# Wider streams for three products, and fourteen unused products in the last stage of a convolution and attention kernel

## The chip, the cores and the metric

The kernel runs on one core of one Trainium2 chip. The metric is the device time of one execution in microseconds (us). TensorE (PE; its weight loads are PEld), VectorE (DVE), ScalarE (ACT), GpSimd (POOL) and SyncE (SP, which issues the DMAs) run their own instruction streams and meet at semaphores. All data is float32. One matrix product of the program shows as two records on TensorE, a transpose as one.

## The reference

```python
x = x + conv3x3_grouped(group_norm(x)) + bias        # 32 images of 16x16 tokens, 128 channels
t = layer_norm(tokens(x))
q, k, v = split(layer_norm(t, g, b) @ w_qkv)           # 8 heads of 16 channels
attn1 = softmax(q @ k_landmark.T)                      # 64 landmarks of 4 tokens each
attn2 = softmax(q_landmark @ k_landmark.T)
attn3 = softmax(q_landmark @ k.T)
z = attn2.T / scale
for _ in range(6):
    az = attn2 @ z
    z = 0.25 * z @ (13*I - az @ (15*I - az @ (7*I - az)))
out = attn1 @ z @ (attn3 @ v) + conv33(v)
t2 = tokens(x) + layer_norm(tokens(x)) * omega + out @ w_out + b_out
n = layer_norm(t2)
features = decode(n)                                   # four nibbles and one value of each token
h = features
for i in range(7):                                     # a 40-wide net, relu but for the last
    h = h @ W[i].T + b[i]
result = t2 + n + one_hot(round(h), where two channels of n pass 0.5)
```

## The kernel before

The work has three stages. The first (to about 322 us) does the convolution, the norms, the projections and the two small softmaxes for sixteen units of two images each. The second (to about 353 us) is the convolution of v. The third, which the change touches, runs the six steps of the inverse and the output of each unit.

The third stage is a list of bodies, each with 28 slots. A body takes two units at a time, `un` 0 and 1, through six steps: slots 0 and 1 of step k hold `first_product`, slots 2 and 3 `second_product`, which go through `four_tiles` (line 1188, tiles `quad<-st` and `quad<-dt,s`; four 64x64 quarters of the array work at once). Slots 2 to 4 begin the next units (`transpose_a`, tile `quad<-ident,a_cur`). `z_w` (line 1204, tile `quad<-st,a_cur`) closes a pair of units at slots 0 and 1 of the following body; it uses two of the four quarters at once, and DVE's `keep_z_w` puts its result into `wblk`.

Into the same slots tables of due times (`STEADY`, `LAST`, `BEFORE_LAST`) put the output of the pair that a body has finished, one or two bodies later. On TensorE these are `sim1` (L1266), `by_landmark` (L1274, transposes that wait for ACT's exponentials `e`), `attn1_w` (L1285, `bank<-wblk,e1t`: a 128x128 load of `e1t`, then 34 columns of `wblk`), `o_by_channel` (L1294, transposes), `out_project` (L1300), `features` (L1310, transposes), six layers of the net (`layer`, L1324: 512 columns each) and `results` (L1334, `bank<-fwl,hb`: a 128x128 load of `hb`, then 32 columns). There are eight pairs of units, so eight bodies with a state, and two more with output alone; in the ninth body, here called the last stage, nothing of the six steps is left, and TensorE waits for the others between the outputs of the last pairs. Each engine works through its own list in order, so an instruction that stands ahead of another on TensorE delays it.

Of the kernel before, what the change touches and what calls it, by code (L numbers as in the profile page):

```python
# [17 lines left out]
P = 128  # L18
# [3 lines left out]
UT = 2 * TOK // P  # L22
# [4 lines left out]
HEADS, D, LM = 8, 16, 64  # L27
PAIRS = HEADS // 2
# [5 lines left out]
SG = LM + D  # L34
# [20 lines left out]
def apart(eng, passed, *waits):  # L55

    values = [(sem, value if isinstance(value, int) else eng.to_reg(value)) for sem, value in waits]
    eng.wait_ge(passed, 1)
    for sem, value in values:
        eng.wait_ge(sem, value)  # L60
# [32 lines left out]
def build(nc, x, conv_w, conv_b, ln_g, ln_b, w_qkv, w_out, b_out, res_k, omega, ffn_w, ffn_b, out):  # L93
# [13 lines left out]
    with ctx:  # L107
        def sb(name, shape, stack=ctx):
            return stack.enter_context(nc.sbuf_tensor(name, shape, F32))
# [4 lines left out]
        def sems(name, n):  # L114
            return [sem(f"{name}{i}") for i in range(n)]
# [6 lines left out]
        y_all = sb("y_all", [P, NU * UT, C])  # L122
# [3 lines left out]
        ident = sb("ident", [P, P])  # L126
# [11 lines left out]
        fwl = sb("fwl", [P, 2])  # L138
# [259 lines left out]
        with nc.Block() as block:  # L398
# [587 lines left out]
        a_cur = sb("a_cur", [P, 2, PU, LM])  # L986
        a_t = sb("a_t", [P, 2, PU, LM])
        s2 = sb("s2", [P, 2, PU, LM])
        st = sb("st", [P, 2, PU, SG])
# [4 lines left out]
        wblk = sb("wblk", [P, 2, PU, 2 * D + 2])  # L994
# [32 lines left out]
        s_wb = sems("wblk_ready", 2)  # L1027
# [45 lines left out]
        GROUPS = NU // 2  # L1073
        SLOTS = 4 * (ITERS + 1)
# [10 lines left out]
        ps_p = bank[0:4]  # L1085
        ps_a, ps_f = bank[4:6], bank[6:8]
        pair_bank = [(*ps_f, *ps_a), (*ps_a, *ps_f)]
        ps_w = [(ps_f[0], ps_a[0]), (ps_a[0], ps_a[1])]
# [8 lines left out]
            "copy_o": (7, 22), "project": (9, 23), "add_y": (10, 24), "rstd": (11, 25), "norm": (12, 26),  # L1097
            "add_norm": 27, "decode": 28, "features": 29, "net": (30, 31, 32, 33, 34, 35), "results": 36, "finish": 36,
        }
        BEFORE_LAST = {"net": (34, 36, 38, 40, 41, 42), "results": 43, "finish": 43}  # L1100

        def due(body, slot, table, *index):

            def at(g):
                t = ({GROUPS - 1: LAST, GROUPS - 2: BEFORE_LAST}.get(g, STEADY)).get(table, STEADY[table])
                for i in index:
                    t = t[i]
                return t

            found = [g for g in range(GROUPS) if (g + 1) * SLOTS + at(g) == body * SLOTS + slot]  # L1110
            assert len(found) < 2
            return found[0] if found else None
# [5 lines left out]
        def bodies(eng, body):  # L1118

            for b in range(GROUPS + 2):  # L1120
                body(b)
# [7 lines left out]
        with nc.Block() as block:  # L1129
# [51 lines left out]
            def _(eng):  # L1181
# [17 lines left out]
                def z_w(body, un):  # L1199
                    apart(eng, s_z, (s_w[un], body * 2 * ITERS))  # L1200
                    for i in range(PU):
                        for r in head_rows:
                            c0 = i % PAIRS * WIDE
                            ins = eng.matmul(ps_p[2 * un + i // PAIRS][r, c0 + LM:c0 + SG], a_cur[r, un, i, :],
                                             st[r, un, i, LM:SG], start=True, stop=True, skip_group_check=True)
                    ins.then_inc(s_zw[un], 1)

                def transpose_a(body, un):
# [62 lines left out]
                def by_landmark(g, un, p):  # L1271
                    nth(eng, s_e1[un], g, PAIRS, p)
                    for t in range(UT):
                        ins = eng.transpose(pair_bank[un][p][:, t * P:(t + 1) * P], e1[:, p, t * P:(t + 1) * P],  # L1274
                                            ident[:, :])
                    ins.then_inc(s_t1[un], 1)

                def attn1_w(g, un, j):
                    if j == 0:
                        eng.wait_ge(s_t1c[un], g * PAIRS + PAIRS)  # L1280
                        eng.wait_ge(s_wb[un], g + 1)
                    for t in range(2):
                        for p in range(PAIRS):
                            c0 = (t * PAIRS + p) * LM
                            ins = eng.matmul(ps_w[un][j][:, c0:c0 + 2 * D + 2],  # L1285
                                             e1t[:, p, (2 * j + t) * P:(2 * j + t + 1) * P],
                                             wblk[:, un, j * PAIRS + p, :], start=True, stop=True,
                                             skip_group_check=True)
                    ins.then_inc(s_o[un], 1)

                def o_by_channel(g, un):
                    eng.wait_ge(s_or[un], g + 1)
                    for t in range(UT):
                        ins = eng.transpose(ps_o[un][:, t * P:(t + 1) * P], o_t[:, un, t, :], ident[:, :])  # L1294
                    ins.then_inc(s_ot[un], 1)

                def out_project(g, un):
                    eng.wait_ge(s_oc[un], g + 1)
                    for t in range(UT):
                        ins = eng.matmul(ps_pr[un][:, t * C:(t + 1) * C], o_c[:, un, t * P:(t + 1) * P], wo[:, :],  # L1300
                                         start=True, stop=True, skip_group_check=True)
                    ins.then_inc(s_pr[un], 1)
# [11 lines left out]
                def layer(g, n):  # L1314

                    src = ft if n == 0 else (ha, hb)[(n - 1) % 2]
                    for un in range(2):
                        if n == 0:
                            eng.wait_ge(s_ftc[un], g + 1)
                        else:  # L1320
                            eng.wait_ge(s_hc[un], (LAYERS - 1) * g + n)
                        for hh in range(2):
                            r, c = head_rows[hh], head_rows[hh ^ un]
                            ins = eng.matmul(ps_f[un][c, :], fw0[r, :] if n == 0 else fwm[r, n - 1, :], src[r, un, :],  # L1324
                                             start=True, stop=True, skip_group_check=True)
                        ins.then_inc(s_h[un], 1)

                def results(g):
                    src = (ha, hb)[(LAYERS - 2) % 2]
                    for un in range(2):  # L1330
                        eng.wait_ge(s_hc[un], (LAYERS - 1) * (g + 1))
                        for t in range(UT):
                            c0 = (un * UT + t) * 2 * D
                            ins = eng.matmul(ps_f[0][:, c0:c0 + 2 * D], src[:, un, t * P:(t + 1) * P],  # L1334
                                             fwl[:, :].rearrange("p (o i) -> p o i", o=1).broadcast_to([P, D, 2]),
                                             start=True, stop=True, skip_group_check=True)
                    ins.then_inc(s_hl, 1)

                def output(body, slot):
                    for un in range(2):  # L1340
                        if (g := due(body, slot, "project", un)) is not None:
                            out_project(g, un)
                        if (g := due(body, slot, "by_channel", un)) is not None:
                            o_by_channel(g, un)
                    if (g := due(body, slot, "results")) is not None:
                        results(g)
                    for un in range(2):
                        for j in range(2):
                            if (g := due(body, slot, "attn_w", un, j)) is not None:
                                attn1_w(g, un, j)  # L1350
                    for n in range(LAYERS - 1):
                        if (g := due(body, slot, "net", n)) is not None:
                            layer(g, n)
                    for un in range(2):
                        for p in range(PAIRS):
                            if (g := due(body, slot, "by_landmark", un, p)) is not None:
                                by_landmark(g, un, p)
                    if (g := due(body, slot, "features")) is not None:
                        features(g)
                    for un in range(2):  # L1360
                        for half in range(2):
                            if (g := due(body, slot, "sim", un, half)) is not None:
                                sim1(g, un, half)

                def body(b):
                    for slot in range(SLOTS):
                        newton(b, slot)
                        output(b, slot)

                bodies(eng, body)  # L1370

# [403 lines left out]
```

## Time and profile before

| what | us |
|---|---|
| median of three runs | 954.67 (950.75 to 955.61) |
| the profiled execution | 954.1 |
| its span, first to last instruction | 952.4 |
| TensorE busy, of the span | 788.7 (83%) |
| VectorE busy | 592.8 (62%) |
| ScalarE busy | 481.3 (51%) |
| GpSimd busy | 369.8 (39%) |
| mean granted TensorE clock | 0.863 |

The granted clock is 1.00 at 2.4 GHz and 0.50 at 1.2 GHz, and takes these two levels alone. A mean of 0.85 over a stretch says that 2 x (1 - 0.85) = 30% of it ran at the lower level. In the tables of stretches, "PE busy" is the time in which a matmul of TensorE was under way and the number in brackets counts its records.

### The profile page before, as it was taken

How to read it: one execution, taken by the hardware profiler on the slowest of the kernel's cores; microseconds unless marked ns; L12 is line 12 of the kernel's file. 1: busy time of each engine (PE TensorE's matmuls, PEld its weight loads, DVE VectorE, ACT ScalarE, POOL GpSimd, SP SyncE). 2: the span in 40 equal slices, each digit the busy share in tenths (PEclk: the TensorE clock that was granted, in tenths of full speed). 3: DMA queues.
4: the chain of work that ended last, by engine and by line, in shares of the span. 5: the costliest groups of instructions: out<-in, count | busy, mean ns of one | idle time of the engine just before them, and what ended most of it. 6: DMA issues, size and time to landing. Idle time of an engine off the chain costs nothing. (4 is left out here: it accounts for less than half of the span.)

```text
span 952.4 us, 30932 instructions
## 1 busy us (share of the span) xinstructions
PE 788.7 (83%) x12618; PEld 584.8 (61%) x12618; DVE 592.8 (62%) x2065; ACT 481.3 (51%) x1353; POOL 369.8 (39%) x781
## 2 busy tenths in 40 slices
PE   3279999999997986685997998997988998988746
PEld 2146666666655536575776777866867867767432
DVE  3057878787877224556767757756766578676320
ACT  1037777777776214443546355364464465552503
POOL 1035454645453003324534444435443445444230
PEclk9689999999999797877988879798797699897757
DMA  4421212121211003112122122122122122221000
GB/s 136 114 80 57 79 51 84 47 80 56 66 37 45 12 20 90 45 52 55 28 61 53 49 71 65 51 52 66 38 56 63 45 55 57 47 55 32 23 1 22
DMA packets 58949, 52.28 MB, mean 55 GB/s; under 512 B 9144, under 2 KB 50616, under 8 KB 58808
## 3 DMA queue, kind: packets, MB, share of 16 engines
q1 hardware_dynamic: 58808, 50.31, 18.7%
q8 instruction: 100, 1.64, 0.7%
q14 instruction: 41, 0.34, 0.1%
HBM read 19.62 MB, written 15.21 MB: 37 GB/s over the span
## 5 line engine op out<-in xcount | busy, mean ns | idle before, releaser
L1188 PE MATMUL quad<-dt,s 64*64 64x80 f32 x3072 | 93.6, 270 | 15.5 <-DVE dt L1512 10.6
L1675 POOL TENSOR_TENSOR et<-st,less 128x64 f32<-128x64 f32 x96 | 30.7, 320 | 188.0 <-DMA sx<-st 187.6
L1188 PEld LDWEIGHTS quad<-dt,s 64*64 64x64 f32 x3072 | 80.6, 163 | 35.7 <-issue 33.8
L1188 PE MATMUL quad<-st 64*64 64x80 f32 x3072 | 81.3, 249 | 10.2 <-DVE st L1525 5.8
L1188 PEld LDWEIGHTS quad<-st 64*64 64x64 f32 x3072 | 69.7, 146 | 25.0 <-issue 22.1
L491 PE MATMUL bank<-pad,wconv 64*64 64x256 f32 x1152 | 79.8, 400 | 3.3 <-ACT xc L840 3.2
L1274 PE MATMUL bank<-ident,e 128*128 128x128 f32 x256 | 49.9, 336 | 36.5 <-ACT e L1421 36.4
L1285 PE MATMUL bank<-wblk,e1t 128*128 128x34 f32 x512 | 76.4, 315 | 1.4 <-ACT e1t L1429 1.4
L1285 PEld LDWEIGHTS bank<-wblk,e1t 128*128 128x128 f32 x512 | 73.5, 231 | 4.2 <-ACT e1t L1429 2.2
L1511 DVE SCALAR_TENSOR_TENSOR dt<-sx,quad 128x256 f32<-128x256 f32 x96 | 40.2, 419 | 54.1 <-DMA sx<-st 48.6
L1390 ACT ACTIVATE s<-quad 128x256 f32<-128x256 f32 x96 | 36.9, 385 | 59.2 <-PE quad L1188 59.1
L1393 ACT ACTIVATE s<-quad 128x256 f32<-128x256 f32 x96 | 36.9, 385 | 54.4 <-DVE dt L1506 54.4
L879 ACT ACTIVATE e<-quad,nm 128x256 f32<-128x256 f32 x128 | 60.8, 475 | 0.0
L1274 PEld LDWEIGHTS bank<-ident,e 128*128 128x128 f32 x256 | 33.7, 166 | 44.0 <-ACT e L1421 41.9
L491 PEld LDWEIGHTS bank<-pad,wconv 64*64 64x64 f32 x1152 | 39.7, 137 | 31.9 <-issue 20.7
L877 ACT ACTIVATE e<-quad,nm 128x64 f32<-128x64 f32 x128 | 40.0, 312 | 27.4 <-DVE nm L738 26.2
L1546 DVE TENSOR_REDUCE mx<-bank 128x8 f32<-128x512 f32 x64 | 43.9, 687 | 14.2 <-PE bank L1266 13.9
L1525 DVE SCALAR_TENSOR_TENSOR st<-quad,et 64x64 f32<-64x64 f32 x192 | 42.7, 222 | 15.1 <-ACT st L1398 9.1
L1710 POOL TENSOR_SCALAR xn<-t,bmv,brs 128x128 f32<-128x128 f32 x64 | 50.7, 804 | 0.0
L544 PE MATMUL quad<-ksb,qblk 32*128 32x320 f32 x256 | 44.9, 495 | 6.7 <-ACT e L879 5.3
L1421 ACT ACTIVATE e<-e 128x512 f32<-128x512 f32 x64 | 39.0, 626 | 19.3 <-DVE e L1552 19.1
L737 DVE TENSOR_REDUCE nm<-quad 128x2 f32<-128x512 f32 x64 | 43.5, 679 | 8.0 <-PE quad L544 7.9
(212 smaller groups left out, 1872.6 us busy)
## 6 DMA issues: line engine op xcount, KB each, us to landing
sx<-st SPq DMA_DIRECT2D x192, 80.0 KB, 2.1
xs<-in_x SPq DMA_DIRECT2D x32, 256.0 KB, 3.4
q_dram<-qsb SPq DMA_DIRECT2D x16, 256.0 KB, 2.0
a_dram<-a_st SPq DMA_DIRECT2D x16, 256.0 KB, 3.3
b_a<-a_dram SPq DMA_DIRECT2D x16, 256.0 KB, 2.9
b_q<-q_dram SPq DMA_DIRECT2D x16, 256.0 KB, 3.3
out<-fin SPq DMA_DIRECT2D x8, 512.0 KB, 4.2
band<-toep SPq DMA_DIRECT2D x8, 288.0 KB, 3.4
```

The lines of the kernel that those rows point to most:

```text
L491: ins = eng.matmul(out_bank[c, 0:TOK], wconv[r, tap, r], pad[r, par, img, dy:dy + SIDE, dx:dx + SIDE], start=(tap == 0), stop=(tap == KS * ...
L544: ins = eng.matmul(quad[:, p, 0:TOK + LM], qblk[r, par, img, :, :].rearrange("p h m -> p (h m)"), ksb[r, par, img, :], start=True, stop=True)
L737: eng.tensor_reduce(nm3[:, of], quad[:, two, 0:TOK], AX.X, ALU.max, negate=True)
L877: eng.activation(e2[:, par, n, :], quad[:, p, TOK:TOK + LM], ACT.Exp, bias=nm2[:, n:n + 1], accum_out=r2[:, par, n:n + 1])
L879: eng.activation(e3[:, img, p, :], quad[:, p, 0:TOK], ACT.Exp, bias=nm3[:, n:n + 1], accum_out=r3[:, par, n:n + 1]).then_inc(s_exp, 1)
L1188: ins = eng.matmul(ps_p[2 * un + crossed][c, cols(i)], lhs(r, crossed * PAIRS + i), rhs(r, crossed * PAIRS + i), start=True, stop=True, sk ...
L1274: ins = eng.transpose(pair_bank[un][p][:, t * P:(t + 1) * P], e1[:, p, t * P:(t + 1) * P], ident[:, :])
L1285: ins = eng.matmul(ps_w[un][j][:, c0:c0 + 2 * D + 2], e1t[:, p, (2 * j + t) * P:(2 * j + t + 1) * P], wblk[:, un, j * PAIRS + p, :], start ...
L1511: eng.scalar_tensor_tensor(dt[:, un, cross, r], sx[:, un, :, r], 3.0, src[:, :, r], ALU.mult, ALU.add)
L1525: ins = eng.scalar_tensor_tensor(st[home, un, cross, LM:SG], tracked(ps_p[2 * un + 1])[home], 0.25, et[away, un, cross, :], ALU.mult, ALU.add)
L1546: eng.tensor_reduce(mx1[:, p, :], src, AX.X, ALU.max).then_inc(s_mx[un], 1)
L1710: ins = eng.tensor_scalar(xn[:, un, t, :], t2[:, un, t, :], bmv[:, un, t, 0:1], brs[:, un, t:t + 1], ALU.subtract, ALU.mult)
```

## The change

`z_w` streams all 80 columns of a state (64 of which nothing reads) where it streamed the 16 that are used. `attn1_w` streams its 34 columns three times over, as 102 columns, into an area that the following product of the bank overwrites; the last product of a bank keeps its 34. `results` streams its two columns 64 times instead of 16. So these three have the same number of products and loads as before. New is `keep_active`, which issues products of `ident` with 512 columns of `y_all` into banks that nothing reads afterwards, at seven slots of the last stage, fourteen in all, and waits once on `wblk`.

```diff
+        ACTIVE = {2: 2, 4: 1, 12: 1, 16: 2, 19: 1, 20: 1, 23: 6}
...
-                            ins = eng.matmul(ps_p[2 * un + i // PAIRS][r, c0 + LM:c0 + SG], a_cur[r, un, i, :],
-                                             st[r, un, i, LM:SG], start=True, stop=True, skip_group_check=True)
+                            ins = eng.matmul(ps_p[2 * un + i // PAIRS][r, c0:c0 + SG], a_cur[r, un, i, :],
+                                             st[r, un, i, :], start=True, stop=True, skip_group_check=True)
...
-                            ins = eng.matmul(ps_w[un][j][:, c0:c0 + 2 * D + 2],
+                            copies = 1 if (t, p) == (1, PAIRS - 1) else 3
+                            cols = wblk.shape[3]
+                            ins = eng.matmul(ps_w[un][j][:, c0:c0 + copies * cols].rearrange("p (o c) -> p o c", c=cols),
                                              e1t[:, p, (2 * j + t) * P:(2 * j + t + 1) * P],
-                                             wblk[:, un, j * PAIRS + p, :], start=True, stop=True,
+                                             wblk[:, un, j * PAIRS + p, :].rearrange("p (o c) -> p o c", o=1)
+                                             .broadcast_to([P, copies, cols]), start=True, stop=True,
                                              skip_group_check=True)
...
-                            ins = eng.matmul(ps_f[0][:, c0:c0 + 2 * D], src[:, un, t * P:(t + 1) * P],
-                                             fwl[:, :].rearrange("p (o i) -> p o i", o=1).broadcast_to([P, D, 2]),
+                            ins = eng.matmul(ps_f[0][:, c0:c0 + P], src[:, un, t * P:(t + 1) * P],
+                                             fwl[:, :].rearrange("p (o i) -> p o i", o=1).broadcast_to([P, LM, 2]),
...
+                def keep_active(times):
+
+                    if times:
+                        eng.wait_ge(s_wb[0], GROUPS)
+                        eng.wait_ge(s_wb[1], GROUPS)
+                    for i in range(times):
+                        eng.matmul(ps_p[i % 4][:, :], ident[:, :],
+                                   y_all[:, 0:UT, :].rearrange("p t c -> p (t c)"), start=True, stop=True,
+                                   skip_group_check=True)
+
                 def body(b):
                     for slot in range(SLOTS):
                         newton(b, slot)
                         output(b, slot)
+                        keep_active(ACTIVE.get(b * SLOTS + slot - GROUPS * SLOTS, 0))
```

TensorE's list from the last `sim1` to the first layer of the last net stands so before the change (one row is a run of like products; a product counts once here):

```order
L1266 MATMUL bank<-klblk,b_q 128x128 x8
L1274 MATMUL bank<-ident,e 128x128 x8
L1285 MATMUL bank<-wblk,e1t 128x34 x16
L1294 MATMUL bank<-ident,o_t 128x128 x4
L1300 MATMUL bank<-wo,o_c 128x128 x4
L1310 MATMUL bank<-ident,feat 128x128 x8
L1324 MATMUL bank<-ft,fw 64x512 x4
```

In the changed kernel the same piece of TensorE's list, behind the last `sim1`, where line 1375 is `keep_active`, is:

```order
L1375 MATMUL quad<-y_all,ident 128x512 x2
L1275 MATMUL bank<-ident,e 128x128 x8
L1375 MATMUL quad<-y_all,ident 128x512
L1288 MATMUL bank<-wblk,e1t 128x102 x7
L1288 MATMUL bank<-wblk,e1t 128x34
L1288 MATMUL bank<-wblk,e1t 128x102 x7
L1288 MATMUL bank<-wblk,e1t 128x34
L1375 MATMUL quad<-y_all,ident 128x512
L1298 MATMUL bank<-ident,o_t 128x128 x4
L1300 MATMUL bank<-wo,o_c 128x128 x4
L1375 MATMUL quad<-y_all,ident 128x512 x6
L1314 MATMUL bank<-ident,feat 128x128 x8
```

Unused products stand at four places of this piece, six of them ahead of the last `features`. The other four stand earlier in the last stage: two behind an earlier `sim1`, one ahead of the `features` of the pair before, one between its layers. The order of all else is kept.

## Rows read from the trace of the kernel before

**Rows 1.** Cores: span and mean granted clock.
```profile
core 0: 952.4 us, clock 0.863
```

**Rows 2.** Sum of six stretches, from one `z_w` to the next, 466.63 to 862.48.
```profile
sum 395.85, PE 350.93 PEld 289.73 DVE 274.24 ACT 209.98 POOL 176.12; mean PE 58.49 PEld 48.29 DVE 45.71 ACT 35.00 POOL 29.35
```

**Rows 3.** Stretches, TensorE alone: length, PE busy (records), granted clock, DMA share, GB/s.
```profile
681.00:684.00 3.00, 3.00 (x29) 1.00 0.59 152
684.20:687.20 3.00, 3.00 (x42) 0.50 0.15 53
...
486.00:512.00 26.00, 23.14 (x567) 1.00 0.20 51
513.50:523.70 10.20, 6.60 (x132) 0.67 0.20 49
...
841.20:844.50 3.30, 3.30 (x70) 0.50 0.00 0
...
462.30:465.60 3.30, 3.27 (x65) 0.50 0.00 0
```

**Rows 4.** Pieces of bodies: length, busy PE, PEld, DVE, ACT, POOL, clock, DMA.
```profile
600.02:604.37 4.35, 4.35 (x90) 3.84 (x89) 3.43 (x14) 2.13 (x4) 1.82 (x3) 1.00 0.00 0
734.43:742.17 7.74, 7.74 (x89) 6.78 (x88) 3.43 (x14) 2.23 (x4) 5.08 (x7) 0.50 0.01 2
604.37:611.09 6.72, 4.48 (x170) 3.68 (x168) 6.36 (x11) 3.54 (x9) 4.86 (x5) 1.00 0.02 5
...
680.81:686.04 5.23, 5.23 (x69) 4.99 (x65) 2.56 (x9) 0.77 (x2) 1.61 (x5) 0.82 0.47 130
611.09:618.12 7.03, 7.03 (x70) 6.79 (x65) 4.24 (x19) 0.77 (x2) 1.56 (x5) 0.60 0.43 124
...
755.32:776.20 20.88, 20.13 (x472) 14.47 (x468) 13.13 (x52) 15.84 (x37) 8.58 (x24) 0.91 0.21 51
776.20:791.59 15.39, 11.74 (x278) 10.12 (x273) 11.82 (x41) 9.51 (x25) 8.90 (x23) 0.89 0.17 41
...
658.09:667.47 9.38, 8.90 (x161) 7.98 (x157) 6.76 (x21) 3.28 (x7) 3.63 (x9) 1.00 0.47 122
```

**Rows 5.** Order of time, TensorE: start, length, line, product, records, idle ahead.
```profile
657.38 0.78 PE L1188 MATMUL quad<-st 64*64 64x80 f32 x32 [0.20 <-DVE st L1525]
658.09 1.97 PE L1285 MATMUL bank<-wblk,e1t 128*128 128x34 f32 x16
...
666.21 1.16 PE L1300 MATMUL bank<-wo,o_c 128*128 128x128 f32 x8
667.47 1.11 PE L1204 MATMUL quad<-st,a_cur 64*64 64x16 f32 x32
...
710.34 1.18 PE L1274 MATMUL bank<-ident,e 128*128 128x128 f32 x8 [1.17 <-ACT e L1421]
```

**Rows 6.** The same view of the last stage.
```profile
872.33 7.04 PE L1285 MATMUL bank<-wblk,e1t 128*128 128x34 f32 x32 [0.69 <-ACT e1t L1429]
879.18 1.95 PE L1310 MATMUL bank<-ident,feat 128*128 128x128 f32 x8
881.82 2.46 PE L1324 MATMUL bank<-ft,fw 64*64 64x512 f32 x8 [0.69 <-ACT ft L1438]
...
891.77 1.65 PE L1324 MATMUL bank<-hb,fwm 64*64 64x512 f32 x8 [0.77 <-ACT hb L1443]
...
901.78 1.11 PE L1274 MATMUL bank<-ident,e 128*128 128x128 f32 x4 [2.64 <-ACT e L1421]
...
915.10 1.11 PE L1294 MATMUL bank<-ident,o_t 128*128 128x128 f32 x4 [2.15 <-POOL o_t L1697]
916.89 2.07 PE L1300 MATMUL bank<-wo,o_c 128*128 128x128 f32 x8 [0.69 <-ACT o_c L1433]
929.07 1.97 PE L1310 MATMUL bank<-ident,feat 128*128 128x128 f32 x8 [10.10 <-DVE feat L1612]
```

**Rows 7.** Groups of TensorE by line and shape: busy, mean ns of one, idle.
```profile
L624 PE MATMUL bank<-v_all,toep 128*128 128x512 f32 x64 | 29.7, 623 | 1.1 <-DVE cs_all L764 1.1
```

## The prediction

> **What bounds the kernel now.** I read the views in this order: the clock of the span, the stretches of the third stage, then single products in order of time. The mean granted clock is 0.863 over 952.4 us [rows 1], so 2 x (1 - 0.863) = 27% of the span ran at the lower level. From one `z_w` to the next the third stage shows six full bodies, together 395.85 us, in which TensorE is busy 350.93 and the next engine, DVE, 274.24 [rows 2]. TensorE idles 44.9 us of that, 7.5 a body, so it sets the pace most of the time, and what makes its products slower makes the body longer.
>
> What does its clock do? From 681 to 684 us TensorE is busy without a gap, all 3.00 us, with the narrow products of `attn1_w`; behind that the clock stands at 0.50 [rows 3]. From 486 to 512 us, with layers of 512 columns and the steps of the inverse, TensorE is busy only 23.14 of 26 us and the clock is 1.00 throughout [rows 3]. So it is not gaps that lose the clock there. Other falls, at 462 (behind `attn1_w`) and at 841 (behind `results`), lie alike: full work follows at 0.50 [rows 3]. I also see one of another kind: 513.5 to 523.7, at 0.67, where TensorE is busy 6.60 of 10.20 us and waits [rows 3].
>
> What a slow clock costs is read from pairs of the same piece. From `z_w` to the next units' transposes it takes 4.35 us at 1.00 and 7.74 at 0.50 [rows 4]: the full price of half the clock, less waits. In the last stage sixteen products of `attn1_w` take 7.04 us [rows 6], against 2 x 1.97 = 3.94 at the fast clock [rows 5], so even a product bound by its load pays.
>
> **The change part by part.** *The six bodies.* I put each piece at the fast clock. `z_w` to transposes: 4.35. Transposes to `attn1_w`: 6.72 [rows 4]. `attn1_w` to `features`: 5.23 at 0.82 and 7.03 at 0.60, that is with 1.88 and 5.62 us slow; the line through both has slope 0.48 and meets no slow time at 4.33. `features` to `results`: 20.88 at 0.91; I leave it at 20.9, for its net goes back and forth between TensorE and ACT (15.84 busy); half its 3.8 us of slow time would be 1.9 a body, kept for the range. `results` to the other unit's `attn1_w`: 15.39 at 0.89, 3.4 slow, so 15.39 - 1.7 = 13.7. `attn1_w` to `z_w`: 9.38 at 1.00 [rows 4]. Together 59.4 a body, 356.3 for six; 395.85 - 356.3 = 39.6 us less.
>
> *What the extra columns cost.* At the fast clock a record of `attn1_w` (34 columns) takes 1.97 / 16 = 123 ns, one of `out_project` (128 columns, the same load) 1.16 / 8 = 145 [rows 5]. The 22 between them hold the tail of the last record, which weighs twice as much in the shorter row. So 68 more columns cost 0 to 22 ns a record; I take 8. A body has 64 records of `attn1_w`, 56 of them wider: 0.45 us. `results`, at 128 columns, 10 ns on 16 records: 0.16. `z_w` takes 1.11 / 32 = 35 ns a record, on two quarters of the array; a step with the same 80 columns takes 0.78 / 32 = 24 on four [rows 5], so 48 on two as an upper bound, and nothing as the lower; I take 0.2 us a call, 0.4 a body. Sum 1.0 a body, 6.1 for six.
>
> One rule speaks against that. The Trainium skill (TensorE: Matmul & The Clock Gate, Part 3: Packing small matmuls) lets a weight load pass beside a running product only where the two use other rows of the array; here both use all rows. With 29.7 / 64 = 464 ns for 512 columns [rows 7], 0.91 a column, 68 columns would add 62 ns to each of 56 x 6 + 56 = 392 records, 24 us. The trace disagrees: by that rule `out_project` would take 94 x 0.91 = 85 ns more a record than `attn1_w`, and it takes 22 at most [rows 5]. It stays as a rival.
>
> *What stays slow.* The fall at 513.5 has no narrow product ahead of it; half of its 2 x 0.33 x 10.2 = 6.7 us, 3.4, is not given back. The two first bodies, ahead of 466, have such waits throughout; I count no gain there.
>
> *The last stage.* An unused product costs 29.7 / 32 = 0.93 us (64 records are 32 products) [rows 7], twice that when slow. At two places they fit a wait: two after `sim1`, 1.9 in 2.64, and one behind the last `attn1_w`, 0.93 in 2.15 [rows 6]. Where they don't fit, the list behind them is later: between `attn1_w` and `features` of the pair before, where no wait stands (879.18), by 0.9; between two layers, 0.93 against 0.77, by 0.2; ahead of the last `attn1_w`, 0.93 against 0.69, by 0.2 [rows 6]. In return the clock should stay up over this work. First unit: transposes 1.11 to half of 1.18, -0.5; `attn1_w` 7.04 to 3.94 + 0.22, -2.9; `features` 1.95 to 1.18, -0.8; first layer 2.46 to the 1.65 of a fast one, -0.8 [rows 5, 6]. Second unit: transposes -0.5, `attn1_w` -2.9, `o_by_channel` 1.11 to 0.59, -0.5, `out_project` 2.07 to 1.16, -0.9. The last `results`, wider, +0.2. Sum -9.8 + 1.5 = -8.3 us.
>
> The six products ahead of the last `features` take 5.6 of the 10.10 us in which TensorE waits for DVE and POOL [rows 6]; that wait itself is not TensorE's, and 4.5 us of it remain idle. I count nothing for a faster `features` and net behind it, with up to 0.8 + 0.8 + 0.8 = 2.4 as the other bound.
>
> The sum, against the profiled execution's own 954.1 us: 954.1 - 39.6 + 6.1 + 3.4 - 8.3 = **916 us** (its time is within 0.1% of the median of 954.67).
>
> **The rivals.** *Half is given back.* TensorE at full speed waits more: transposes to `attn1_w` is at full clock already and still 6.72 us, with PE busy 4.48 [rows 4]. New falls in such waits, or DVE and ACT as the pace, would leave half of the 39.6: 916 + 20 = 936. For it: pieces with waits, as `results` to `attn1_w` (PE 11.74 of 15.39); against it: TensorE's 89% over the six bodies [rows 2].
>
> *The load doesn't hide the columns*, by the rule above: 62 - 8 = 54 ns more on 392 records, 21 us: 937.
>
> *The clock doesn't heed columns*, the case on the other side. If a product counts alike however narrow, TensorE's activity is as before, the clock falls where it did, and only costs are left: the 6.1 for the extra columns and 1 in the last stage; some 3 more for `attn1_w` in slow stretches (`out_project` slow 2.07 / 8 = 259 against 220 ns); the unused products at 1.86 each, 1.9 + 1.1 + 1.1 + 1.2 at the places above and 1.1 where six take 11.2 of 10.1. Together 16 us: 970. It decides if the clock stays at 0.50 behind `attn1_w` as before.
> The Trainium skill (TensorE: Matmul & The Clock Gate, HAM oscillation) names idle gaps between products as what loses the fast clock; taken alone, that is this rival. The 3.00 busy us before the fall at 684 speak against it [rows 3].
>
> **How the numbers follow.** The forecast has 0.70, half given back 0.18, the load 0.05, the clock unmoved 0.05, no change within 0.5% 0.02. Faster by over 0.5% (4.8 us, about what a measurement of this kernel can tell from none) is 0.93, same 0.02, slower 0.05. The range reaches down to 899: no cost for columns (6), nothing left slow (3), the tail's 2.4 and half of the 11 us kept for `features` to `results`; and up to 938, which takes in half given back and the load.
>
> **What the profile after would show.** Right: a mean clock near 0.95, bodies of 60 to 62 us, `attn1_w` at 2.0 us for 16 records and no fall behind it; `z_w` at 1.3; in the last stage `attn1_w` near 4.2. Wrong: the clock at 0.50 behind 102-column products; 16 records of `attn1_w` at 3 us; bodies still over 64 us with the clock up, and TensorE waiting for DVE or ACT longer than 7.5 us a body; or unused products that end after the wait they were to fill.

## The result, and the profile after

The changed kernel took 918.64 us (median of four runs, 914.95 to 921.2) against 955.14 for the kernel before on the same chip: ratio 0.9623, 95% interval 0.9577 to 0.9669. The forecast was 916, within 3 us of that. Part of this closeness is luck: the way to it had one wrong step and three smaller misses, and they partly cancel.

The profiled execution took 919.28 us. The cores' view, beside [rows 1], gives its span and clock:

```profile
core 0: 917.6 us, clock 0.932
```

The span is 34.8 us shorter. Cut at the same places as before (the third body's `z_w` and the end of the sixth full body), it divides into -5.4 ahead of the bodies (466.63 before, 461.18 after), -23.3 in the six bodies and -6.0 in the last stage (89.9 before). The prediction had 0, -30.1 and -8.3.

The stretches of the kernel after, first the sum of the six bodies, to be read against [rows 2]; then pieces as in [rows 4] (length; busy time of PE, PEld, DVE, ACT and POOL; clock; DMA share; GB/s); the last row is the last stage:

```profile
sum 372.51, PE 318.33 PEld 258.45 DVE 278.29 ACT 209.20 POOL 176.35; mean PE 53.05 PEld 43.08 DVE 46.38 ACT 34.87 POOL 29.39
...
400.28:406.60 6.32, 6.32 (x88) 5.44 (x89) 1.96 (x7) 2.13 (x4) 0.00 (x0) 0.73 0.01 4
406.60:411.99 5.39, 4.26 (x171) 3.57 (x169) 4.15 (x10) 3.55 (x9) 0.00 (x0) 1.00 0.08 18
...
584.57:589.34 4.77, 4.77 (x89) 4.13 (x89) 3.98 (x17) 2.13 (x4) 1.73 (x3) 1.00 0.00 0
589.34:596.17 6.83, 4.49 (x170) 3.68 (x169) 6.47 (x11) 3.54 (x9) 4.96 (x5) 1.00 0.02 5
...
745.77:760.53 14.76, 11.49 (x277) 9.74 (x273) 11.66 (x39) 9.63 (x25) 8.88 (x23) 0.88 0.18 44
806.65:824.32 17.67, 11.56 (x278) 9.97 (x273) 11.81 (x41) 9.63 (x25) 8.84 (x23) 0.90 0.16 40
...
833.69:917.60 83.91, 63.86 (x404) 36.80 (x404) 29.41 (x95) 26.45 (x44) 21.16 (x24) 0.89 0.05 13
```

TensorE's busy time in the six bodies fell by 350.93 - 318.33 = 32.6 us, the bodies by 23.3. The difference, 9.3, went into waits: TensorE now idles 372.51 - 318.33 = 54.2 us, 9.0 a body where it had idled 7.5. In the six bodies the clock no longer falls behind `attn1_w`; it falls behind waits. TensorE's stretches alone show both kinds, as [rows 3] did before (length, PE busy, clock, DMA share, GB/s):

```profile
596.17:599.90 3.73, 3.73 (x41) 1.00 0.49 140
...
622.90:626.10 3.20, 0.45 (x5) 1.00 0.11 27
626.30:629.50 3.20, 3.20 (x69) 0.50 0.00 0
```

The first row is `attn1_w` of one unit, with some records behind it, at full clock. The DMA moves 140 GB/s meanwhile, against 152 in the like stretch before [rows 3], so lighter DMA traffic is not what kept the clock up. In the second row TensorE has work for 0.45 of 3.20 us, because it waits for the exponentials of `by_landmark`; in the third row the work behind that wait runs at half the clock. All six bodies have such a fall, always between `results` and the other unit's `attn1_w`.

In order of time, TensorE alone, beside [rows 5, 6]:

```profile
658.94 3.76 PE L1288 MATMUL bank<-wblk,e1t 128*128 128x102 f32 x32
710.73 1.32 PE L1205 MATMUL quad<-st,a_cur 64*64 64x80 f32 x32
745.77 2.05 PE L1338 MATMUL bank<-fwl,hb 128*128 128x128 f32 x16
...
843.51 6.03 PE L1288 MATMUL bank<-wblk,e1t 128*128 128x102 f32 x32 [0.69 <-ACT e1t L1444]
851.20 1.18 PE L1314 MATMUL bank<-ident,feat 128*128 128x128 f32 x8
875.40 3.75 PE L1288 MATMUL bank<-wblk,e1t 128*128 128x102 f32 x32
882.64 1.16 PE L1304 MATMUL bank<-wo,o_c 128*128 128x128 f32 x8 [0.69 <-ACT o_c L1448]
883.64 5.32 PE L1375 MATMUL quad<-y_all,ident 128*128 128x512 f32 x12
893.92 1.97 PE L1314 MATMUL bank<-ident,feat 128*128 128x128 f32 x8 [4.96 <-DVE feat L1627]
896.58 2.46 PE L1328 MATMUL bank<-ft,fw 64*64 64x512 f32 x8 [0.69 <-ACT ft L1453]
```

One unit's `attn1_w`, 32 records, takes 3.76 us with 102 columns. The kernel before has 32 records at full clock in one row too, in order of time on TensorE:

```profile
415.50 3.76 PE L1285 MATMUL bank<-wblk,e1t 128*128 128x34 f32 x32
```

The same 3.76, though 28 of the 32 records have sixty-eight more columns: here these columns cost nothing.

On the chip of the first four experiments the kernel before ran from 941 to 975 us (median 959.36), and the ratios given for them use undisturbed runs alone, of which it has 7 in 23 and the kernel with unused products alone 2 in 12, so they show too little gain and are rough against each other: by the medians of all runs the four stand at 0.967, 0.993, 0.965 and 0.990, in the order below.

### The profile page after: what moved, and what is told of

It is laid out like the page before. It is cut to its first block and busy times, and to the rows that moved or that the text cites. A ratio compares the mean times of both kernels' runs of the same rounds, so it can differ in the third digit from the quotient of the medians.

```text
span 917.6 us, 30995 instructions
## 1 busy us (share of the span) xinstructions
PE 757.0 (82%) x12646; PEld 548.7 (60%) x12646; DVE 597.4 (65%) x2065; ACT 480.8 (52%) x1353; POOL 370.4 (40%) x781
## 5 line engine op out<-in xcount | busy, mean ns | idle before, releaser
L1189 PE MATMUL quad<-dt,s 64*64 64x80 f32 x3072 | 85.2, 252 | 14.1 <-issue 8.0
L1189 PEld LDWEIGHTS quad<-dt,s 64*64 64x64 f32 x3072 | 72.4, 148 | 33.6 <-issue 31.5
L1275 PE MATMUL bank<-ident,e 128*128 128x128 f32 x256 | 46.1, 312 | 36.8 <-ACT e L1436 36.8
L1288 PE MATMUL bank<-wblk,e1t 128*128 128x102 f32 (+1 forms) x512 | 65.1, 285 | 0.7 <-ACT e1t L1444 0.7
L1288 PEld LDWEIGHTS bank<-wblk,e1t 128*128 128x128 f32 x512 | 62.5, 201 | 3.7 <-ACT e1t L1444 1.6
L1275 PEld LDWEIGHTS bank<-ident,e 128*128 128x128 f32 x256 | 30.3, 154 | 47.6 <-ACT e L1436 44.3
```

The lines of the kernel that those rows point to most:

```text
L1189: ins = eng.matmul(ps_p[2 * un + crossed][c, cols(i)], lhs(r, crossed * PAIRS + i), rhs(r, crossed * PAIRS + i), start=True, stop=True, sk ...
L1288: ins = eng.matmul(ps_w[un][j][:, c0:c0 + copies * cols].rearrange("p (o c) -> p o c", c=cols), e1t[:, p, (2 * j + t) * P:(2 * j + t + 1) ...
```

## The experiments

**Wide products alone, unused products alone.** The first has the three wide streams and no unused product:

```diff
-        ACTIVE = {2: 2, 4: 1, 12: 1, 16: 2, 19: 1, 20: 1, 23: 6}
+        ACTIVE = {}
```

> All three products wide, no unused product. Theory (narrow streams lose the clock, wide ones keep it): the gain ahead of the last stage stays, which in the two traces is 862.48 - 833.69 = 28.8 us; of the last stage's 6.0 us most goes, since its waits lose the clock again. About 925 us, 920 to 930; mean clock above 0.90. Rival (idle gaps alone lose the clock, so what fills gaps brings the gain): the clock falls as in the kernel before and the extra columns cost up to 7 us, 955 to 962.

The second has the three streams as in the kernel before and the fourteen unused products.

```diff
-                            copies = 1 if (t, p) == (1, PAIRS - 1) else 3
+                            copies = 1
```

(with the narrow slices of `z_w` and `results` put back likewise)

> The fourteen unused products, and the three products narrow as before. Theory: nothing changes ahead of the last stage, and in it the narrow products still lose the clock between the unused ones: 948 to 955. Rival (gaps alone): the last stage keeps its clock and gains 8 us or more, 946 or less; the bodies before it are as they were in both.

Measured: wide alone 0.9774 (0.971 to 0.9839), unused alone 0.9919 (0.9799 to 1.0038). The second interval takes in 1, so what the unused products bring is read from the trace alone. The six bodies and the last stage of each, wide alone first:

```profile
462.32:840.02 377.70, 320.79 (x7298) 260.22 (x7299) 278.52 (x943) 208.69 (x492) 175.89 (x402) 0.96 0.23 58
840.02:928.20 88.18, 57.85 (x376) 38.16 (x376) 29.36 (x95) 26.43 (x44) 21.11 (x24) 0.74 0.04 13
```

and with the unused products alone:

```profile
466.39:863.00 396.61, 354.01 (x7296) 292.97 (x7296) 276.20 (x945) 211.15 (x492) 176.41 (x402) 0.85 0.21 55
863.00:946.50 83.50, 65.32 (x405) 36.49 (x404) 28.85 (x92) 26.54 (x44) 21.10 (x24) 0.86 0.05 13
```

The two parts are apart in place: the wide streams bring all of what the bodies gain (377.70 against 396.61), the unused products all but 2 us of what the last stage gains (83.50 and 83.91 with them, 88.18 and 89.92 without). In the last stage that is not what was expected of the second kernel: with the three products narrow the filled waits alone brought 89.92 - 83.50 = 6.4 us, though the clock still fell behind the first `attn1_w`. There filling the waits brought more than widening the products, 6.4 us against 1.7.

**Which of the wide products.** One kernel widens `attn1_w` alone, one `z_w` and `results` alone; neither has unused products.

```diff
-                            ins = eng.matmul(ps_p[2 * un + i // PAIRS][r, c0:c0 + SG], a_cur[r, un, i, :],
-                                             st[r, un, i, :], start=True, stop=True, skip_group_check=True)
+                            ins = eng.matmul(ps_p[2 * un + i // PAIRS][r, c0 + LM:c0 + SG], a_cur[r, un, i, :],
+                                             st[r, un, i, LM:SG], start=True, stop=True, skip_group_check=True)
...
-                            ins = eng.matmul(ps_f[0][:, c0:c0 + P], src[:, un, t * P:(t + 1) * P],
-                                             fwl[:, :].rearrange("p (o i) -> p o i", o=1).broadcast_to([P, LM, 2]),
+                            ins = eng.matmul(ps_f[0][:, c0:c0 + 2 * D], src[:, un, t * P:(t + 1) * P],
+                                             fwl[:, :].rearrange("p (o i) -> p o i", o=1).broadcast_to([P, D, 2]),
```

> Only attn1_w wide. Theory: it stood ahead of ten of the falls between 458 and 866 us of the kernel before, results ahead of five, z_w ahead of one; so some two thirds of the gain of the three wide products, 930 to 940, and the falls behind results are still there. Rival (gaps alone): 954 to 960.

```diff
-                            copies = 1 if (t, p) == (1, PAIRS - 1) else 3
+                            copies = 1
```

> Only z_w and results wide. Theory: the falls behind attn1_w stay, those behind results go unless the wait that follows loses the clock anyway; 940 to 950. If the parts add, this run's gain and that of the run with attn1_w alone make up that of all three. Rival (gaps alone): 955 to 960.

Measured: 0.9747 (0.9661 to 0.9832) and 1.0011 (0.9956 to 1.0066). Stretches with `attn1_w` alone wide: the six bodies, then the two first pieces of a body:

```profile
467.00:834.02 367.02, 319.79 (x7296) 261.64 (x7297) 276.12 (x943) 208.95 (x492) 176.41 (x402) 0.94 0.23 59
...
709.99:714.37 4.38, 4.34 (x88) 3.86 (x88) 4.03 (x17) 2.13 (x4) 1.29 (x3) 1.00 0.00 0
714.37:719.91 5.54, 4.27 (x171) 3.57 (x169) 5.21 (x8) 3.54 (x9) 5.39 (x5) 1.00 0.08 19
```

and the six bodies with `z_w` and `results` alone wide:

```profile
461.61:853.80 392.19, 342.75 (x7298) 280.75 (x7298) 277.60 (x945) 209.13 (x492) 175.79 (x402) 0.90 0.22 56
```

`attn1_w` alone does all that the three do together. From `attn1_w` to `features` it takes 4.40 to 4.66 us in all six bodies, at full clock, where the kernel before takes 5.23 to 7.02 with 1.9 to 5.7 us of it slow. Its six bodies are also shorter than those of four traces in which all three are wide (372.51, 373.30, 377.32 and 377.70), by 5.5 to 10.7 us. The other two bring 5 us ahead of the bodies (461.61 against 466.63) and little behind: in five of their six bodies the clock still falls behind the narrow `attn1_w`, where the piece from it to `z_w` takes 11.8 to 12.05 us instead of 9.38. The falls behind `results` were not cured by its columns: they are there with it wide and with it narrow. `results` alone was not tried.

**What the wide `z_w` costs.** The changed kernel once more, as the measure on this chip, and one in which `z_w` is wide only in the second body, where the 5 us come from:

> The changed kernel as it is, for comparison on the same chip: 0.962 of the kernel before.

```diff
-                            ins = eng.matmul(ps_p[2 * un + i // PAIRS][r, c0:c0 + SG], a_cur[r, un, i, :],
-                                             st[r, un, i, :], start=True, stop=True, skip_group_check=True)
+                            lo = 0 if body == 1 else LM
+                            ins = eng.matmul(ps_p[2 * un + i // PAIRS][r, c0 + lo:c0 + SG], a_cur[r, un, i, :],
+                                             st[r, un, i, lo:SG], start=True, stop=True, skip_group_check=True)
```

> As the changed kernel, but z_w streams 80 columns only where it stands in the second body, and 16 in the six after it. In the traces the wide z_w costs 4.77 - 4.34 = 0.43 us from z_w to the next transposes, and from there to attn1_w 6.83 - 5.54 = 1.3 us, because a copy of DVE then begins behind GpSimd's long add and takes 2.28 instead of 0.22 us. Theory: 1.7 us less in each of six bodies, 10 in all: ratio to the kernel before 0.951. Rival A (only the columns cost): 0.959. Rival B (the wide z_w holds the clock in these bodies): falls behind z_w come back, ratio 0.965 or more.

Measured: 926.48 us, 0.9653 (0.9596 to 0.971), and 917.5 us, 0.9557 (0.9498 to 0.9615). The two were run on the same chip; the intervals overlap, so the pieces have to bear this out. From `z_w` to the transposes it takes 4.34 us, and from there to `attn1_w` 5.53 to 5.59 in five of six bodies, where the changed kernel takes 6.83. So the wide `z_w` costs a body 0.43 us by its columns and 1.3 by something else; the ratio lies between the 0.951 expected where both go and the 0.959 where the columns alone go. The kernel after shows what, DVE and then GpSimd in order of time:

```profile
718.41 2.28 DVE L1504 COPY st<-w_all 128x128 f32<-128x128 f32 x1
720.61 0.86 DVE L1508 SCALAR_TENSOR_TENSOR st<-quad,rc,ident 128x256 f32<-128x256 f32 x2
...
718.25 2.36 POOL L1734 TENSOR_TENSOR fin<-t,xn 128x1024 f32<-128x1024 f32 x1
```

The same view with `attn1_w` alone wide:

```profile
717.29 0.22 DVE L1504 COPY st<-w_all 128x128 f32<-128x128 f32 x1
718.21 1.94 DVE L1610 SCALAR_TENSOR_TENSOR cand<-xn,idx_big 128x224 f32<-128x224 f32 x1
...
717.54 2.36 POOL L1734 TENSOR_TENSOR fin<-t,xn 128x1024 f32<-128x1024 f32 x1
```

A copy that starts 0.25 us ahead of GpSimd's long add takes 0.22 us; one that starts 0.16 behind it takes 2.28 and ends with it. The start of the next units' first step waits behind that copy.

**The copies earlier.** To test that, DVE's two copies were put one slot earlier, and then two, with all else as in the changed kernel:

```diff
-                    eng.tensor_copy(st[:, un, :, LM:SG],
-                                    w_all[:, bass.ds(body * 2 + un, 1), :, :].rearrange("p u n d -> p (u n) d"))
...
+                    if slot in (2, 3):
+                        eng.tensor_copy(st[:, slot - 2, :, LM:SG],
+                                        w_all[:, bass.ds(body * 2 + slot - 2, 1), :, :]
+                                        .rearrange("p u n d -> p (u n) d"))
```

> As the changed kernel, but DVE's copy into st stands one slot earlier in its list, ahead of the last two subtractions of sim1, so that it is done before GpSimd's long add begins. Theory (the copy is blocked while that add runs): it takes 0.22 us in every body, transposes to attn1_w goes from 6.83 to about 5.6 us, 7 us less in all: ratio 0.955. Rival (the next instruction of DVE that wants the same is blocked and the wait moves on): 0.962 as before.

Measured: 927.57 us, 0.9649 (0.9602 to 0.9696): no gain. The block only moved from the first copy to the second, as its two rows on DVE show:

```profile
475.38 0.38 DVE L1550 COPY st<-w_all 128x128 f32<-128x128 f32 x1
476.90 2.15 DVE L1550 COPY st<-w_all 128x128 f32<-128x128 f32 x1
```

With both copies two slots earlier (`if slot in (1, 2)`):

> As the changed kernel, z_w wide everywhere, but both of DVE's copies into st stand two slots earlier in its list (a slot earlier moved the block from the first to the second copy). Theory (the copy is blocked by GpSimd's long add, and that is the 1.3 us from transposes to attn1_w): both copies take 0.2 to 0.4 us, the piece takes about 5.6 us in place of 6.8, 7 us less in all, 0.992 of the changed kernel. Rival: another instruction of DVE ahead of the state is blocked instead, and the piece stays at 6.8.

Measured: 912.57 us, 0.955 (0.9505 to 0.9595), with the columns of `z_w` untouched. All sixteen copies are short now (this line's view: count, shortest, median and longest in ns):

```profile
L1550 DVE COPY st<-w_all x16: 215/224/227, 355.7 to 773.4; 128x128 f32<-128x128 f32 x16
```

and the piece from the transposes to `attn1_w` takes 5.67 in all six bodies. The 1.1 to 1.3 us a body were the copy behind the add.

**The falls between `results` and `attn1_w`.** Unused products in each steady body: one behind `results`, two ahead of the third of the four runs of transposes (`by_landmark`) of that unit.

```diff
+                        if body < GROUPS:
+                            fill(ps_f[1], 1)
...
+                    if slot == 21 and 1 <= body < GROUPS:
+                        eng.wait_ge(s_t1c[1], (body - 1) * PAIRS + 1)
+                        fill(ps_a[0], 2)
```

> As the changed kernel, with three more unused products of 512 columns in each steady body, where TensorE waits for the exponentials between results and the second attn1_w: one behind results, two ahead of the third run of transposes. Theory (the falls left in the six bodies, 25 us of slow time, come from these waits): they go, and the piece falls from 16.4 to 14 or 15 us, 8 to 14 us less: ratio 0.950. Rival (the piece is paced by the DMA, DVE and ACT that TensorE waits for): the clock stays up and the time does not move, 0.96 to 0.965.

Measured: 919.4 us, 0.957 (0.9519 to 0.9621), some 7 us under the changed kernel on that chip. The six bodies and one such piece, then TensorE's order of time in that piece:

```profile
462.85:831.37 368.52, 330.30 (x7332) 260.35 (x7333) 276.03 (x943) 207.68 (x492) 176.00 (x402) 0.98 0.23 59
...
744.18:758.15 13.97, 13.08 (x283) 9.68 (x278) 11.83 (x41) 9.48 (x25) 8.86 (x23) 1.00 0.18 45
```

```profile
746.08 1.02 PE L1377 MATMUL bank<-y_all,ident 128*128 128x512 f32 x2
752.02 1.99 PE L1377 MATMUL bank<-y_all,ident 128*128 128x512 f32 x4
754.32 0.66 PE L1275 MATMUL bank<-ident,e 128*128 128x128 f32 x4 [0.31 <-ACT e L1447]
```

The last product's wait is 0.31 us, as the unused ones fill what stood there. The six pieces take 18.01, 13.90, 15.22, 15.88, 13.97 and 17.90 us; in the four in the middle the clock stays up, the first and the last still have 3.3 and 6.8 us at half of it, and in the third body (15.22) 3.4 us at half of it came later, behind a wait of 1.85 us for POOL. So unused products cure most of these falls, and the bodies are 377.32 - 368.52 = 8.8 us shorter than those of the changed kernel on that chip, 4.0 shorter than in its first trace. But even at full clock the piece takes up to 15.88 us, 2.2 over the forecast.

**The last stage.** The unused product that stood ahead of `features` of the pair before moves one slot earlier, ahead of the first `attn1_w`, the one between layers goes, and four more stand ahead of the last `features`:

```diff
-        ACTIVE = {2: 2, 4: 1, 12: 1, 16: 2, 19: 1, 20: 1, 23: 6}
+        ACTIVE = {2: 2, 3: 1, 16: 2, 19: 1, 20: 1, 23: 10}
```

> As the changed kernel, with the unused products of the last stage placed otherwise: ten and not six ahead of the last features, one ahead of the first attn1_w, none ahead of the features of the pair before and none between its layers. Theory: the wait ahead of features shrinks from 5.0 to about 1.5 us and the clock holds, so features takes 1.2 and the first two layers 1.65 each (2.4 us less); the first attn1_w takes 3.8 in place of 6.0 (2.2 less), its features come 0.9 earlier: 5 us less, ratio to before 0.957. Rival (the clock falls all the same, or ten products end after the wait): 0.962 or more.

Measured: 915.79 us, 0.9599 (0.9556 to 0.9641). Its interval overlaps that of the changed kernel, whose ratio was 0.9623 and 0.9653 on two other chips, so the runs alone don't tell the two apart. The last stage in the trace, then TensorE in it:

```profile
834.00:911.10 77.10, 62.29 (x410) 35.36 (x410) 29.38 (x95) 26.45 (x44) 21.12 (x24) 0.96 0.05 14
```

```profile
843.83 3.75 PE L1288 MATMUL bank<-wblk,e1t 128*128 128x102 f32 x32
880.09 9.49 PE L1375 MATMUL quad<-y_all,ident 128*128 128x512 f32 x20
890.41 1.09 PE L1314 MATMUL bank<-ident,feat 128*128 128x128 f32 x8 [0.82 <-DVE feat L1627]
892.19 1.56 PE L1328 MATMUL bank<-ft,fw 64*64 64x512 f32 x8 [0.69 <-ACT ft L1453]
```

77.10 us against 83.91: the first `attn1_w` at 3.75 instead of 6.03, and behind ten unused products, which end 0.82 us ahead of what TensorE waits for, `features` takes 1.09 instead of 1.97 and the first layer 1.56 instead of 2.46.

How much of this the new list did is told by the seven traces that have the old list and a wide `attn1_w`. In four of them, the first one included, the clock fell over the first `attn1_w`; in the other three it stayed up and `attn1_w` took 3.76, as in the changed kernel on another chip:

```profile
851.90 3.76 PE L1288 MATMUL bank<-wblk,e1t 128*128 128x102 f32 x32 [0.69 <-ACT e1t L1444]
```

So what the moved product does is not shown. What the ten products do is: from the last `features` to `results` it takes 12.96 us with them, in the two traces that have them, and 15.1 to 17.0 with six, in all seven. The whole last stage takes 77.1 and 77.3 us against 79.5 to 87.3.

**Together.** First the narrow `z_w` (but for the second body) with the steady unused products; then both with the copies two slots earlier and the moved list of the last stage:

> z_w wide in the second body alone, and three more unused products in each steady body. The two gave 0.990 and 0.992 of the changed kernel apart. Theory (one shortens the start of a body, the other its waits in the second half): they add, 0.982 of the changed kernel, ratio to before 0.948. Rival (without the wide z_w the clock is lost there more often): 0.955.

> All four: attn1_w and results wide, z_w wide in the second body alone, the three unused products in each steady body, the copies two slots earlier, and the last stage as in the run with its products moved. If they add: ratio to before 0.940 to 0.945, about 900 us. Rival (the pieces then wait for the state's DMA and for ScalarE, which none of these changes): 0.95.

Measured: 906.5 us, 0.9489 (0.9449 to 0.9528), and 899.32 us (897.1 to 902.3), 0.9417 (0.9383 to 0.945). The last is the fastest kernel here, 2% under the changed one. In the first of them three of six bodies start slow; one such start, from `z_w` to `attn1_w`:

```profile
461.67:475.10 13.43, 12.56 (x257) 11.05 (x257) 11.54 (x38) 5.89 (x12) 6.70 (x8) 0.62 0.08 21
```

That is 13.43 us against 4.34 + 5.6 = 9.9 at full clock, with TensorE busy almost throughout: behind a narrow `z_w` the clock does fall at times. In the eight traces with `z_w` wide throughout no fall begins between `z_w` and `attn1_w` of the six bodies. In the full combination this hardly shows, as its six bodies and its last stage say:

```profile
460.38:818.69 358.31, 324.48 (x7334) 255.73 (x7333) 274.46 (x942) 207.81 (x492) 177.12 (x402) 0.99 0.24 61
818.69:896.00 77.31, 63.36 (x410) 35.90 (x410) 28.60 (x95) 26.46 (x44) 21.33 (x24) 0.93 0.05 15
```

At a clock of 0.99 the bodies still take 358.31 / 6 = 59.7 us. That is near the 59.4 that the prediction put for a body at full clock, but by pieces that offset each other: 1.0 us less ahead of the first `attn1_w`, 0.9 less from `features` to `results`, and 2.1 more behind `results`.

## Why the prediction was right, and where it was wrong

*The mechanism held.* That narrow products behind a full load, not gaps alone, lose the clock was the step on which the sign hung. `attn1_w` with more columns and nothing else changed took TensorE's busy time in the six bodies from 350.93 [rows 2] to 319.79, and the falls behind it went in every body. The rival in which the clock doesn't heed columns (970 us) is out. Gaps count as well: the falls that are left stand behind waits, as at 622.90, and products put into them took the fall away in four of six bodies. The Trainium skill (TensorE: Matmul & The Clock Gate, HAM oscillation) names such gaps, and for the falls that are left the trace agrees (busy 0.45 of 3.20 us ahead of the one at 626). Those behind `attn1_w` in the kernel before went with wider columns alone, and ahead of some of them TensorE had been busy without a gap (3.00 of 3.00 us [rows 3]).

*The load hides the columns.* Predicted 8 ns a record, bounds 0 to 22; measured 3.76 us for 32 records with 34 columns and for 32 of which 28 have 102, so 0. `z_w` was put at 0.2 us more a call and took 1.32 instead of 1.11. The rule of the Trainium skill (TensorE: Matmul & The Clock Gate, Part 3: Packing small matmuls) would have made that 62 ns a wider record; the measurement decides against it here.

*The pieces of a body.* `z_w` to transposes: 4.75 predicted, 4.77 measured. `attn1_w` to `features`: 4.56 predicted, 4.40 to 4.84 measured. `attn1_w` to `z_w`: 9.6 predicted, 9.37 to 9.41 measured but for one of 10.48. `features` to `results`: left at 20.9, measured 20.0 in the mean; of the 1.9 that was kept for the range 0.9 came. Transposes to `attn1_w`: 6.72 predicted, 6.83 measured, but the row it was taken from was no floor. In that body of the kernel before the copy on DVE had met GpSimd's add already: four of the six bodies had one such long copy, the changed kernel has it in all six. A body of the kernel before without it, at full clock, showed what the piece takes then:

```profile
805.30:810.84 5.54, 4.27 (x171) 3.57 (x169) 5.21 (x8) 3.54 (x9) 5.39 (x5) 1.00 0.07 18
```

***The step that failed*** is "`results` to the other unit's `attn1_w`: 15.39 at 0.89, 3.4 slow, so 15.39 - 1.7 = 13.7". It measured 16.4 in the mean (17.11, 14.82, 17.09, 16.97, 14.76, 17.66): 2.5 us a body with the 0.16 for the wide `results`, 15 us over six. Of these 3.4 had been held for one fall of this piece, and the shorter `features` to `results` gave back 5. Two things were wrong in it. One row stood for six whose mean was 16.14, so in the mean the piece did not get shorter at all. And its fall was put down to narrow products: the prediction says that the fall at 841, behind `results`, lies like those behind `attn1_w`. But ahead of it TensorE had been busy 2.53 of 3.70 us, as its stretch in the kernel before shows:

```profile
837.40:841.10 3.70, 2.53 (x24) 1.00 0.30 71
```

TensorE waits there for ACT's exponentials, wider columns don't end that wait, and the fall behind it stayed. In the changed kernel TensorE is busy 11.5 of 14.8 to 17.7 us of this piece and waits for the exponentials 3.3 us in the short ones and 3.6 to 6.1 in the long. The view of waits over the bodies (450 to 840 us; idle in us, times, longest) says the same:

```profile
PE bank L1275 <- ACT e L1436: 28.4, 20, 2.8
```

Before it was 24.3 us in 17 waits. At full clock, with the waits filled, the short kind of the piece took 13.90 and 13.97, so 13.7 was not wrong for the body that its row came from; it was wrong that the change would bring it there, and for the other bodies. "Half is given back" had named this very piece; of its size, 20 us, about a third came (30.1 - 23.3 = 6.8).

Why the piece has two lengths stays open. It is not the clock: of the two shown above, 14.76 and 17.67 us, both have some 3.5 us slow (2 x 0.12 x 14.76, 2 x 0.10 x 17.67). In the four long ones the slowest of the transfers into `sx` land 3.3 to 4.0 us after their issue, in the two short ones 2.1, and DVE waits for them, as here in order of time:

```profile
809.35 0.42 DVE L1526 SCALAR_TENSOR_TENSOR dt<-sx,quad 128x256 f32<-128x256 f32 x1 [1.59 <-DMA sx<-st]
```

Both lengths are there at full clock too (16.15, 13.89 and 15.62 in bodies of the fastest kernel without slow time). What makes the landing late was not tried.

*Ahead of the bodies* nothing was counted, and 5.4 us came, 3.1 of them in two pieces of the second body: `z_w` to transposes 7.67 to 6.32, transposes to `attn1_w` 7.11 to 5.39. The waits there were taken for the cause of the slow clock; `z_w` had a part in it, for with `attn1_w` alone wide the third body began at 467.00, with `z_w` and `results` alone at 461.61. Where the third body begins differs from one execution to the next (464.81 in another of the changed kernel); what all traces agree on is the second of these pieces, 5.39 to 5.53 us in the eleven with `z_w` wide there and 7.09 to 7.16 in the three with it narrow. This miss and the failed step pull apart, and so the sum came out closer than its steps; that is luck.

*The last stage* gave 6.0 of 8.3. Wrong was the first `attn1_w`, put at 4.16: the clock fell 1.1 us into it and it took 6.03, in this execution; in another of the same kernel it took 3.76. The second took 3.75; `features` of the pair before took 1.18 and `out_project` 1.16, as predicted. Six unused products do end too early: TensorE waits 4.96 us more (4.5 predicted), `features` runs at 1.97, and nothing was gained there; ten of them, in the experiment, brought 0.9 on `features` and 0.9 on the first layer.

*The signs named beforehand.* The mean clock is 0.932, near 0.95, and a body takes 372.51 / 6 = 62.1 us, just over the 60 to 62 named. One sign of being wrong came, TensorE waits 9.0 us a body, more than 7.5; and over one `attn1_w` with 102 columns, the one of 6.03 us, the clock did fall.

## What to carry to other kernels

Look at what TensorE did ahead of each fall of its clock: if it was busy, see whether its products were narrow, and widen the one that stands directly ahead of the falls before any other; here one product of three carried the whole gain of the six bodies. Price a piece at full clock only after asking who sets its length: where TensorE waits inside it, half the slow time is not what you get back. A product that fills a wait should end close to the wait's end: here the work behind ran slow where 3.6 to 5.0 us of wait were left, and at full clock where 0.82 was left.

## What was not expected of the hardware

A DVE copy of 128x128 values that starts just behind GpSimd's 128x1024 add takes 2.28 us instead of 0.22, and lets nothing of DVE's list pass; where the copy comes first, the next DVE instruction with two operands in SBUF behind the add's start takes 1.94 us instead of 0.38. So 0.2 us more on TensorE cost 1.3 us a body by a change of order on two engines that the edit doesn't touch. The Trainium skill (SBUF — State Buffer, Who interferes with whom) says that DVE and GpSimd share one pair of ports, and that of two instructions that use it the one that issues first keeps it to its end while the other is blocked. The rows agree: the copy that starts 0.16 us behind the add ends with it.
